# Graph attention layer: gathering old rows ahead of storing new rows on GpSimd

## The edit

In the step of GpSimd in the edge stage, the block that gathers old rows (tile s-11) is moved ahead of the block that stores new rows (tile s-13). Its waits move with it, unchanged. The two gathers of source rows and the copies of indices stay behind both.

```diff
--- before.py
+++ after.py
@@ -635,6 +635,18 @@
 
                 def step(at):
                     ahead, g, t, o, e = at(-1), at(0), at(10), at(11), at(13)
+                    if o.live:
+                        k = o.slot(4)
+                        if o.after(3):
+
+                            pool.wait_ge(stored, 16 * (o.n - 2))
+                        if o.after(4):
+
+                            pool.wait_ge(row_linked, o.n - 3)
+                            pool.wait_ge(state, STATE * (o.n - 4) + 1)
+                        pool.wait_ge(r_taken, (o.n - k) + 4)
+                        own_wait(pool)
+                        pool.indirect_dma_start(old[:, k], None, state_rows, bass.IndirectOffsetOnAxis(taken_r[:, o.slot(16), 0:1], 0)).then_inc(old_landed[k], 16)
                     if e.live:
                         k = e.slot(4)
 
@@ -644,18 +656,6 @@
                             pool.wait_ge(stored, 16 * e.n)
                         own_wait(pool)
                         pool.indirect_dma_start(state_rows, bass.IndirectOffsetOnAxis(taken_r[:, e.slot(16), 1:2], 0), new[:, k], None).then_inc(stored, 16)
-                    if o.live:
-                        k = o.slot(4)
-                        if o.after(3):
-
-                            pool.wait_ge(stored, 16 * (o.n - 2))
-                        if o.after(4):
-
-                            pool.wait_ge(row_linked, o.n - 3)
-                            pool.wait_ge(state, STATE * (o.n - 4) + 1)
-                        pool.wait_ge(r_taken, (o.n - k) + 4)
-                        own_wait(pool)
-                        pool.indirect_dma_start(old[:, k], None, state_rows, bass.IndirectOffsetOnAxis(taken_r[:, o.slot(16), 0:1], 0)).then_inc(old_landed[k], 16)
                     if g.live:
                         k = g.slot(4)
                         pool.wait_ge(x_taken, (g.n - k) + 4)
```

More of the change, by code:

```diff
@@ L637, in step @@
                     ahead, g, t, o, e = at(-1), at(0), at(10), at(11), at(13)
[L638 to L644, removed]
-                        own_wait(pool)
-                        pool.indirect_dma_start(state_rows, bass.IndirectOffsetOnAxis(taken_r[:, e.slot(16), 1:2], 0), new[:, k], None).then_inc(stored, 16)
                     if o.live:
@@ L658, in step @@
                         pool.indirect_dma_start(old[:, k], None, state_rows, bass.IndirectOffsetOnAxis(taken_r[:, o.slot(16), 0:1], 0)).then_inc(old_landed[k], 16)
+                    if e.live:
+                        k = e.slot(4)
+                        pool.wait_ge(new_made, e.n + 1)
+                        pool.wait_ge(state, STATE * e.n + 5)
+                        if e.after(1):
+                            pool.wait_ge(stored, 16 * e.n)
+                        own_wait(pool)
+                        pool.indirect_dma_start(state_rows, bass.IndirectOffsetOnAxis(taken_r[:, e.slot(16), 1:2], 0), new[:, k], None).then_inc(stored, 16)
                     if g.live:
```

## What the kernel has to compute

```python
h = jnp.maximum(_layernorm(x), 0.0)                 # x: 100000 x 256
xp = (h @ W).reshape(n, 8, 32)
e = leaky_relu(a_src[src] + a_dst[dst], 0.2)        # edges and self loops
m = segment_max(e, dst); ex = exp(e - m[dst])
denom = segment_sum(ex, dst)
alpha = ex / (denom[dst] + 1e-16)
out = segment_sum(alpha[:, :, None] * xp[src], dst)
r = out.reshape(n, 256) + bias + h
hn = layernorm(r) * ln_g + ln_b
x = x + relu(hn @ W1 + b1) @ W2 + b2
```

## Baseline

| what | value |
|---|---|
| measured time, median of 3 runs | 3699.02 us (3696.59 to 3701.26) |
| profiled execution, its own time / span | 3698.67 us / 3696.8 us |
| first and last start of the store of new rows (L646) | 986.1 us, 2284.8 us |
| busy from 950 to 2250 us: TensorE, VectorE, ScalarE, GpSimd | 951 us, 731 us, 290 us, 765 us |
| granted TensorE clock from 950 to 2250 us | 0.80 (0.77 to 0.78 in five stretches of 100 us) |
| DMA share from 950 to 2250 us | 0.28 |
| mean time of GpSimd's issues L646, L658, L669, L670 | 1010, 973, 947, 944 ns |
| idle time of GpSimd before all L658, L669, L670 | 72.5, 61.5, 59.7 us |
| issue to landing, median: store L646, old rows L658 | 2.5 us, 2.8 us |
| longest issue to landing of the store L646 | 4.6 us |

### One profiled run, no edit

How to read it: one execution, slowest core, us unless ns; L and a number is a source line. 1 busy time by engine, 2 the same in 40 slices (tenths; PEclk the granted TensorE clock), 3 DMA queues, 4 the chain that set the end, 5 groups by cost and what they waited for, 6 DMA issues and landing times. The chain is left out here.

```text
span 3696.8 us, 82948 instructions
## 1 busy us (share of the span) xinstructions
PE 3239.9 (88%) x20502; PEld 2807.3 (76%) x20572; DVE 2644.8 (72%) x8373; ACT 2301.4 (62%) x5441; POOL 2455.7 (66%) x2667
## 2 busy tenths in 40 slices
PE   6999999999577777777777775799999999999999
PEld 6999999999354555555555453699999999999998
DVE  7888888888455555555555554877777777777776
ACT  6999999999222222222222222888888888888885
POOL 3555555555565555655555553988888888888884
PEclk9999999999788777788787876899999999999999
DMA  6999999999422222222222222666666666666663
GB/s 237 378 379 379 379 380 379 380 378 372 138 78 82 73 77 78 77 81 76 78 76 77 80 73 80 218 229 230 225 230 227 226 231 224 227 229 224 229 230 115
DMA packets 295864, 754.02 MB, mean 204 GB/s; under 512 B 36791, under 2 KB 138805, under 8 KB 295733
## 3 DMA queue, kind: packets, MB, share of 16 engines
q1 hardware_dynamic: 261236, 669.95, 50.6%
q0 software_dynamic: 34496, 82.74, 7.9%
HBM read 384.59 MB, written 367.97 MB: 204 GB/s over the span
## 5 line engine op out<-in xcount | busy, mean ns | idle before, releaser
L525 PE MATMUL p<-wx,hT 128*128 128x272 f32 x4704 | 712.5, 293 | 0.0
L525 PEld LDWEIGHTS p<-wx,hT 128*128 128x128 f32 x4704 | 635.5, 189 | 0.0
L1097 PE MATMUL p<-nT,w1p 128*128 128x512 f32 x2352 | 610.6, 395 | 6.9 <-DVE uT L961 6.9
L1085 PE MATMUL p<-w2p,uT 128*128 128x256 f32 x4704 | 598.0, 283 | 0.9 <-DVE y L991 0.9
L1085 PEld LDWEIGHTS p<-w2p,uT 128*128 128x128 f32 x4704 | 563.2, 189 | 1.2 <-issue 1.1
L1014 POOL TENSOR_TENSOR r<-hs_,msg 128x1024 f32<-128x1024 f32 x196 | 472.0, 2408 | 94.6 <-issue 58.4
L1097 PEld LDWEIGHTS p<-nT,w1p 128*128 128x128 f32 x2352 | 429.2, 188 | 92.9 <-issue 7.1
L701 ACT ACTIVATE stt<-pS 128x8 f32<-128x8 f32 x196 | 34.7, 177 | 727.8 <-DVE stt L804 720.4
L459 POOL TENSOR_TENSOR norm<-ven,half 128x4 f32<-128x4 f32 x196 | 203.3, 1037 | 416.5 <-issue 374.6
L1017 POOL TENSOR_TENSOR xb<-xs_,b2b 128x1024 f32<-128x1024 f32 x196 | 469.9, 2398 | 0.0
L646 POOL DMA_INDIRECT state_rows<-new,taken_r x196 | 198.0, 1010 | 366.6 <-DVE weight L843 201.3
(11 more groups left out here) (147 smaller groups left out, 7054.5 us busy)
## 6 DMA issues: line engine op xcount, KB each, us to landing
xp_rows<-ev SPq DMA_DIRECT2D x196, 544.0 KB, 4.4
state_rows<-es SPq DMA_DIRECT2D x196, 544.0 KB, 5.5
xs<-in_x SPq DMA_DIRECT2D x196, 512.0 KB, 6.2
xs_<-in_x SPq DMA_DIRECT2D x196, 512.0 KB, 3.3
msg<-state_rows SPq DMA_DIRECT2D x196, 512.0 KB, 5.5
out<-y SPq DMA_DIRECT2D x196, 512.0 KB, 4.4
mask_rows<-mk SPq DMA_DIRECT2D x49, 384.0 KB, 2.9
mks<-mask_rows SPq DMA_DIRECT2D x49, 384.0 KB, 3.4
```

The costliest lines, as they stand in the source:

```text
L525: nc.tensor.matmul(p1[:, q, 0:DX], hT[d][:, j, c, q * P:(q + 1) * P], wx[e][:, c], start=(n == 0 and c == 0), stop=False)
L1085: ins = nc.tensor.matmul(p3[:, q // 2, (q % 2) * D:(q % 2 + 1) * D], uT[d][:, j, c, q * P:(q + 1) * P], w2p[e][:, c], start=(n == 0 and c ...
L1097: nc.tensor.matmul(p2[:, o_], w1p[e][:, c, o_ * P:(o_ + 1) * P], nT[d][:, j, c], start=(n == 0 and c == 0), stop=False)
```

## On the chip

The edit saved 5.9% of the run time.

The kernel with the change takes 3481.12 us (3478.54 to 3483.68, 4 runs) against 3700.14 us for the kernel before, run beside it: a ratio of 0.9408, 95% interval 0.9392 to 0.9424. The profiled span is 3481.8 us. In the changed kernel L649 is the gather of old rows and L658 the store of new rows; the other lines keep their numbers.

What follows compares the result with a forecast made beforehand. A loop through GpSimd's order (old rows, L804, L821, store, next gather) bounds most edge steps; four steps take 22.8 instead of 26.6 us, saving 186 to 235 us over 196 steps: 3482 us, range 3445 to 3535.

Steps and rivals of the forecast that it cites:

- the chain over TensorE: Edge stage: expected close behind GpSimd's issue as next limit; L750 ended 1.22 us before L804 began, allowing about 5.1 us.
- plain step: Edge-stage step bounded by the loop through GpSimd's order, not released by L750; forecast to shrink from 6.26 to about 5.1 us.
- one step in four: Edge-stage step whose L804 was released by TensorE's L750; about 7.5 us, forecast to keep its length.
- the sample step: The one edge-stage step read from the timeline before the change, new row ready at 1507.49 us; gave the 6.26 us.

## Afterwards

### Why the prediction was right

The measured time is 3481.12 us; 3482 us was forecast, with a range of 3445 to 3535.

The main cause is shown: the gather of the next tile's old rows stood behind GpSimd's wait for the new row and behind the store's issue, and that closed a loop through VectorE and the gather's own transfer that set the length of most steps. With the gather ahead of both, the step fell from 6.66 to 5.54 us. With the gather at the head but made to wait for the new row, the kernel took 3569.76 us: taking the store's issue out of the loop gave 132 us, and taking the wait out after it 89. With the gather moved the other way, behind two more issues of 1.25 us and no work added, the kernel took 4093.66 us, and VectorE waited for old rows in 192 of 195 steps where it had been 140.

Point by point:

- *No work goes away; the wait of 1.03 us and the issue of 1.30 us leave the loop.* Right. GpSimd's idle time before its four issues fell by 224 us, and their busy time did not.
- *The gather's own wait, for the landing of the store of the step before, is over when GpSimd gets there, as 3.8 us stand against a landing of 2.5.* Right in the outcome: that landing ended GpSimd's idle time before the gather 4 times, for 7.6 us in all, and the stores landed in a median of 2.5 us as before. But the margin is not 1.3 us. Plain gathers do start about 3.8 us after that store (3.82 to 3.89 by tile in the median), but in no run does one start less than 3.29 us after it, and with the gather of destination terms left out, so one issue less in each step, 128 of 193 start at 3.3 to 3.4 us. The landing is not yet the start of what waited for it, and the margin is about 0.5 us.
- *What binds next is GpSimd's issue, 5.2 to 5.3 us a step, with the chain over TensorE close behind.* Right in the first part. Leaving out the gather of destination terms shortened the stage, from first store to last, by 54 us in the new order and by 3 in the old one. Something is close behind too, as only 0.28 of the 1.25 us a step came through; whether that is the chain over TensorE or the gather's own wait is not shown.
- *A plain step shrinks from 6.26 to about 5.1 us; one step in four keeps its 7.5 us.* Here two sizes were off, in the same direction. From 1050 to 2000 us the three plain steps had taken 6.42 us on average and not the 6.26 of the sample step, and take 5.02, so each gave 1.40 us and not 1.16. The long step did not keep its length: it fell from 7.70 to 7.31 us. The sum for four steps was 22.8 us, measured 22.4. The sum for before was not consistent: 7.5 + 3 x 6.26 is 26.3 us, while 26.6 us is four times the average of 6.66, which with plain steps of 6.26 leaves 7.9 and not 7.5 us for the long one.
- *0.95 to 1.2 us a step, 186 to 235 us in all.* The lower end is the sum's saving of 3.8 us for four steps and gives 3513 us. The upper end takes a plain step's saving for all four, against the forecast's own word that the long step keeps its length. The 3482 us forecast, 217 us less, stood well inside, and the two traces show 218 from first store to last. So the mechanism was right, and that the forecast came within 1 us is luck.
- *A higher granted clock might shorten the chain a little.* Right in kind: 0.80 before, 0.88 after from 1050 to 2000 us. With an unused product on TensorE the old order had 0.85; its long step fell by 0.35 us in that stretch and by 0.24 over the stage, and the kernel took 16 us less. So most of the 0.39 us by which the changed kernel's long step fell, 19 us over 49 groups, may be the clock; for the changed kernel itself that is an inference, since no run held its clock back.

How much of an issue is in the way can be read from a row only if one knows what the row ends at. The Trainium skill, in "Perfetto Trace Analysis", section "DMA Instruction — SWDGE (GPSIMD)", says that such an instruction ends in the profile when its descriptors have been generated, and not when the data have moved. The trace agrees: the gather takes 0.97 us on GpSimd and lands 2.8 us after its issue (3.0 in the changed kernel).

### What to carry to other kernels

On an engine that issues in program order, a blocking wait also delays every later issue that does not need it: write the transfer that opens the next turn ahead of the one that closes this turn. Follow the loop in the timeline from landing to landing and add up what stands between; a step gets shorter by what is moved out, until the next limit. The engine's idle time before the blocking issue, here 366.6 us, tells that the engine's own work is not the limit, and once it has gone, taking work off that engine pays: one issue less gave 54 us between first and last store in the new order, and 3 in the old one. When the margin of a wait is worked out, count to the start of what waits and not to the landing: here 3.3 us and not 2.5.

### What had not been expected of the hardware

- An issue behind a small copy does not always follow it at once. In the changed kernel the gather of old rows starts 0.30 us after the issue before it and 0.16 us after the copy of source indices, but 0.80 us after the copy of row indices, which writes the very indices that this gather reads. The two cases of copies from the timeline of GpSimd:

```profile
1500.22 0.21 POOL L632 COPY taken_x<-x_index 128x8 int32 x1
1500.59 0.97 POOL L649 DMA_INDIRECT old<-state_rows,taken_r  x1 [0.16 <-issue]
```

```profile
1515.71 0.20 POOL L687 COPY taken_r<-row_index 128x8 int32 x1
1516.71 0.97 POOL L649 DMA_INDIRECT old<-state_rows,taken_r  x1 [0.80 <-DVE weight L843]
```

  In the old order the store, with its wait, stood between that copy and the gather and hid it. It comes once in four steps; no run here took it away, so what it costs the kernel stays open.
- Between the end of L821, which makes the new row, and the store that waited for it stood 1.03 us in the old order (median of 196), where an issue that waits for nothing follows the one before after 0.30 us. The gather that waited for a store to land started 3.3 to 3.4 us after that store, with a median landing of 2.5 us. In both cases 0.8 to 1.0 us passed between the arrival and the start of what waited for it; what fills that time is not shown.
- TensorE's granted clock changed with nothing but the order of issues on GpSimd: 0.70 from 1050 to 2600 us with the gather behind the others, 0.80 in the old order, 0.88 in the new one. The products of a tile are the same in all three; the steps are shorter. These figures are means over two levels: in single microseconds of the old order the clock was 0.50 from 1500 to 1502 and 1.00 from 1503 to 1506.
